# Keys and queries of each head as seven half-size products from the fourth slab on, with weight sums by GpSimd

### What is the reference?

```python
x = x + 0.5 * ffn(layernorm(x), W)        # ternary weights, x quantised to 8 bits
x = x + attn(layernorm(x))                # below
x = x + 0.5 * ffn(layernorm(x), W)

# attn: D = 2048, 16 heads of 128
q = (x @ Wq.T).reshape(b, l, H, K) * K ** (-0.5)
k = (x @ Wk.T).reshape(b, l, H, K)
v = (x @ Wv.T).reshape(b, l, H, V)
g = jax.nn.log_sigmoid(x @ Wg.T).reshape(b, l, H, K)
# for every token: S = S * exp(g) + k v^T ;  y = q S
o = layernorm(y) @ Wo.T
```

### What does the change do?

In the heads of slabs 3 to 7 (80 of 128 heads) keys and queries together, before 32 matmuls of 512 columns, become seven products of 8 matmuls with 256 columns: U gathers A11, S2, S3 and T4's product in one bank, W takes A12, V takes S1 and S4; ScalarE copies U and V out between products, VectorE adds the pieces. The gate projection stays. GpSimd forms four sums of weight blocks (128 x 1024 each) for each head, in the ring buffer and, for T4, in the output staging tile. VectorE forms four sums of the slab's activations (128 x 2048 each) before the heads. The buffer of these sums was that of the next slab's quantised rows, so these now go through a staging tile in eight halves, one in each of heads 4 to 11, and the sums for the next P1 are made after the last head.

```diff
@@ -170,7 +174,7 @@
 
     def groups(phase):
         if phase[0] == "H":
-            return 48
+            return 64 if paired(phase[1]) else 48
         if seven(phase):
             return 28
         if phase[0] == "P6":
...
@@ -379,12 +386,37 @@
             return {"A11": quarter(g, 0, 0), "A12": quarter(g, 0, 1), "A22": quarter(g, 1, 1), "S3": quarter(g, 1, 0),
                     "S1": summed(0), "S2": summed(1), "S4": summed(2)}[OPERAND[m]][:, :, cs]
 
+        X5, X3 = (lsg[:].bitcast(F16)[:, i * 256:(i + 1) * 256] for i in range(2))
+        Q = lsg[:].bitcast(F16)[:, 512:1024]
+
+        stage = ostb[:, 3072:4096]
+
+        def lq(g, half, part):
...
+        def lq(g, half, part):
+
+            return xTof(g)[:].rearrange("p (k i h s) -> p k i h s", k=2, h=2, s=256)[:, part, :, half, :]
+
+        def lsum(name):
+
+            return summed({"S2": 0, "S1": 1, "S4": 2, "S3": 3}[name])
+
+        def raw_weights(n, part, j):
+
+            return buf(n)[:, 0:6144].rearrange("p (k i c) -> p k i c", k=2, c=384)[:, part, :, j * 128:(j + 1) * 128]
+
+        def weight_sum(n, name):
+
+            if name == "T1":
+                return raw_weights(n, 0, 2).bitcast(F16)
+            at = {"T3": buf(n)[:, 6144:7168], "T2": buf(n)[:, 7168:8192],
+                  "T4": ostb[:, place(n) * 1024:(place(n) + 1) * 1024]}[name]
+            return at.bitcast(F16).rearrange("p (i c) -> p i c", c=128)
+
...
@@ -506,7 +547,9 @@
             def crossings(done):
 
                 (kind, g), b = done
-                if kind == "H" and crossed("A", g + 1) and g + 1 < NSL and 1 <= b - ahead_at(g) <= 4:
+                if kind == "H" and paired(g) and g + 1 < NSL and 0 <= b - 4 < 8:
+                    cross_half(g + 1, b - 4)
+                elif kind == "H" and crossed("A", g + 1) and g + 1 < NSL and 1 <= b - ahead_at(g) <= 4:
                     cross("A", g + 1, b - ahead_at(g) - 1)
                 if kind == "P1" and g > 0 and crossed("Y", g - 1) and b <= 1:
                     cross("Y", g - 1, 2 * b)
...
@@ -627,6 +670,27 @@
                 e.dma_start(out=s_t[q].rearrange("p (c w) -> p c w", c=4)[:, :, half * 2048:(half + 1) * 2048],
                             in_=tern8[half][:].rearrange("p (c w) -> p c w", c=4)).then_inc(*TW[half].up(q, by=16))
 
+            def weight_sums(g, h):
+
+                n = unit_of[("H", g), h]
+                b11, b12, b22 = raw_weights(n, 0, 1), raw_weights(n, 0, 2), raw_weights(n, 1, 2)
+                e.wait_ge(*landed(n))
+                e.tensor_tensor(weight_sum(n, "T3"), b22, b12, ALU.subtract).then_inc(*PD.up())
+                e.wait_ge(*PD.own())
+                e.tensor_tensor(weight_sum(n, "T1"), b12, b11, ALU.subtract).then_inc(*PD.up())
+                e.wait_ge(*PD.own())
+                e.tensor_tensor(weight_sum(n, "T2"), b22, weight_sum(n, "T1"), ALU.subtract
+                                ).then_inc(*PD.up("T2", g, h))
+
+            def last_weight_sum(g, h):
+
+                n = unit_of[("H", g), h]
+                if h < 3:
+                    e.wait_ge(*OD[place(n)].of(*slot_before["H", g][place(n)]))
+                e.wait_ge(*PD.of("T2", g, h))
+                e.tensor_tensor(weight_sum(n, "T4"), raw_weights(n, 1, 1), weight_sum(n, "T2"), ALU.subtract
+                                ).then_inc(*PD.up("T4", g, h))
+
             for b in range(4):
                 if b == 1:
                     for n in range(4):
@@ -654,8 +718,21 @@
                             tern_back(1, half)
                         for half in range(2):
                             tern_out(1, half)
+                    if paired(g - 1):
+                        weight_sums(g - 1, 0)
+                        weight_sums(g - 1, 1)
                     e.wait_ge(*VD.of("ev", ("P5", g - 2), groups(("P5", g - 2)) - 1))
                     load_x(g)
+                elif paired(g - 1):
+                    weight_sums(g - 1, 0)
+                    weight_sums(g - 1, 1)
+                if paired(g - 1):
+                    last_weight_sum(g - 1, 0)
+                    last_weight_sum(g - 1, 1)
+                    for h in range(2, H):
+                        weight_sums(g - 1, h)
+                        last_weight_sum(g - 1, h)
+                    continue
                 for h in range(H):
                     if late(h) >= g - 1:
                         cast(unit_of[("H", g - 1), h])
...
@@ -836,7 +913,57 @@
                                       now[:, h * 128:(h + 1) * 128], start=False, stop=True)
                 mm.then_inc(*TD.up("Y", g, hg, t))
 
+            def paired_heads(g):
+                phase = ("H", g)
+                xt = xTof(g)
+
+                def half(n, k, b, moving, opens):
+
+                    for i in range(8):
+                        mm = e.matmul(bank(phase, k)[:, 0:256], b[:, i, :], moving[:, i, :],
+                                      start=opens and i == 0, stop=i == 7, skip_group_check=True)
+                    return mm
+
+                for h in range(H):
+                    n = unit_of[phase, h]
+                    G, U, W, V = range(4 * h, 4 * h + 4)
+                    e.wait_ge(*landed(n))
+                    open_bank(phase, G)
+                    for ic in range(NB):
+                        mm = e.matmul(bank(phase, G), buf(n)[:, ic * 384:ic * 384 + 128],
+                                      xt[:, ic * SLAB:(ic + 1) * SLAB], start=ic == 0, stop=ic == NB - 1)
+                    mm.then_inc(*TD.up("proj", g, h, 0))
+                    open_bank(phase, U)
+                    half(n, U, raw_weights(n, 0, 1), lq(g, 0, 0), True).then_inc(*TD.up("A11", g, h))
+                    open_bank(phase, W)
+                    half(n, W, raw_weights(n, 1, 1), lq(g, 0, 1), True).then_inc(*TD.up("A12", g, h))
+                    if h > 0:
+                        post(g, h - 1)
+                    else:
+                        e.wait_ge(*VD.of("S2", "L", g))
+                    e.wait_ge(*PD.of("T2", g, h))
+                    e.wait_ge(*SD.of("X1", g, h))
+                    half(n, U, weight_sum(n, "T2"), lsum("S2"), False).then_inc(*TD.up("S2", g, h))
+                    open_bank(phase, V)
+                    half(n, V, weight_sum(n, "T1"), lsum("S1"), True).then_inc(*TD.up("S1", g, h))
+                    if h == 0:
+                        e.wait_ge(*VD.of("S3", "L", g))
+                    e.wait_ge(*SD.of("X2", g, h))
+                    half(n, U, weight_sum(n, "T3"), lsum("S3"), False).then_inc(*TD.up("S3", g, h))
+                    if h >= 4:
+                        step(g, h // 4 - 1, h % 4)
+                    if h == 0:
+                        e.wait_ge(*VD.of("S4", "L", g))
+                    e.wait_ge(*SD.of("X5", g, h))
+                    half(n, V, raw_weights(n, 1, 2), lsum("S4"), False).then_inc(*TD.up("S4", g, h))
+                    e.wait_ge(*PD.of("T4", g, h))
+                    e.wait_ge(*SD.of("X3", g, h))
+                    half(n, U, weight_sum(n, "T4"), lq(g, 1, 1), False).then_inc(*TD.up("unit", n))
+
...
@@ -992,6 +1119,41 @@
                 e.wait_ge(*VD.own())
                 e.tensor_tensor(out, a, b, op).then_inc(*VD.up(name, kind, g))
 
+            def key_sum(g, name):
+
+                before = ("P5", g - 1)
+                if name == "S1":
+                    for t in range(TPS):
+                        e.wait_ge(*XT[t].of("L", g))
+                        if not seven(before):
+                            e.wait_ge(*XT[t].of("C", g - 1))
+                if seven(before):
+                    e.wait_ge(*TD.of("fat", before, {"S1": 19, "S2": 23, "S4": 27, "S3": 27}[name]))
+                    for i in (4, 5) if name == "S3" else ():
+                        e.wait_ge(*OD[i].of(*slot_before["H", g][i]))
+                a, b, op = {"S1": (lq(g, 1, 0), lq(g, 1, 1), ALU.add),
+                            "S2": (lsum("S1"), lq(g, 0, 0), ALU.subtract),
+                            "S3": (lq(g, 0, 0), lq(g, 1, 0), ALU.subtract),
+                            "S4": (lq(g, 0, 1), lsum("S2"), ALU.subtract)}[name]
...
@@ -1071,10 +1233,43 @@
                                 E2[:].rearrange("p (t a c) -> p t a c", a=2, c=64), ALU.mult
                                 ).then_inc(*VD.up("ev", ("H", g), 3 * h + 1))
 
+            def keys_first(g, h):
+
+                k2 = kt[h % 2][:].rearrange("p (t a c) -> p t a c", a=4, c=64)[:, 0:2, 0:4:3, :]
+                e.wait_ge(*SD.of("X1", g, h))
+                e.wait_ge(*TD.of("A12", g, h))
+                e.tensor_tensor(X1[:], bank(("H", g), 4 * h + 2)[:, 0:256], X1[:], ALU.add
+                                ).then_inc(*VD.up("ev", ("H", g), 4 * h + 2))
+                e.wait_ge(*SD.of("E2", g, h))
+                e.wait_ge(*VD.own())
+                e.tensor_tensor(k2, X1[:].rearrange("p (t a c) -> p t a c", a=2, c=64),
```

(134 more changed lines are left out.)

### What did one profiled run look like?

One profiled execution on the slowest core, in us unless ns is written; L12 is line 12 of the kernel. 1 busy time (PEld: TensorE's weight loads), 2 busy tenths in 40 slices (PEclk: granted clock), 3 DMA queues, 4 the chain that ended last, 5 costly groups with the idle time before them and its releaser, 6 DMA issues.

```text
span 3356.0 us, 48231 instructions; the slowest of 8 cores (3287.9 to 3356.0 us)
## 1 busy us (share of the span) xinstructions
PE 3207.4 (96%) x17052; PEld 1531.1 (46%) x17052; DVE 2227.8 (66%) x3999; ACT 718.1 (21%) x1290; POOL 58.0 (2%) x108
## 2 busy tenths in 40 slices
PE   2999999996899999999999999999999999999999
PEld 1444544442444444444544454444544445444544
DVE  6637668564685578846787477856788477826655
ACT  5412311021210222002221122102220122212210
POOL 0000000000000000000000000000000000000000
PEclk9999999998999999999999999999999999999999
DMA  9899779699586886776585765866677754755443
GB/s 278 186 217 201 156 162 266 208 211 132 153 231 194 213 228 188 210 215 179 162 224 176 221 177 164 232 193 198 176 196 214 216 164 161 216 156 163 131 157 139
DMA packets 347644, 643.04 MB, mean 192 GB/s; under 512 B 277664, under 2 KB 277696, under 8 KB 305936
## 3 DMA queue, kind: packets, MB, share of 16 engines
q1 hardware_dynamic: 332576, 546.36, 55.3%
q0 software_dynamic: 14832, 93.58, 16.3%
HBM read 573.82 MB, written 83.89 MB: 196 GB/s over the span
## 4 chain that ended last, share of the span: by engine, by line
PE 85%; DMA 5%; DVE 4%; SPq 4%; issue 2%; ACT 0%; another core or an unknown queue 0%; DVEq 0%; ACTq 0%; POOLq 0%
PE pj L850 35%; PE pj L719 31%; PE pj L771 11%; PE pT L771 3%; DMA ring<-wh 2%; SPq L494 2%; DMA ring<-wo 1%; DVE bnL L1007 1%; SPq L483 1%; DMA fw<-fw 1%; SPq L503 1%; PE pP L822 1%; PE pY L832 1%; PE pA L801 1%; PE pY L835 1%
## 5 line engine op out<-in xcount | busy, mean ns | idle before, releaser
L850 PE MATMUL pj<-xT,ring 128*128 128x512 bf16 x6144 | 1371.7, 381 | 34.6 <-DMA ring<-wh 34.0
L719 PE MATMUL pj<-ring,xT 128*128 128x512 bf16 (+1 forms) x4864 | 1062.1, 380 | 13.9 <-DMA ring<-wo 5.7
L850 PEld LDWEIGHTS pj<-xT,ring 128*128 128x128 bf16 x6144 | 591.4, 98 | 719.1 <-issue 49.8
L719 PEld LDWEIGHTS pj<-ring,xT 128*128 128x128 bf16 (+1 forms) x4864 | 475.1, 98 | 585.1 <-issue 23.9
L1050 DVE TENSOR_TENSOR_SCAN Cs<-rest_s,lsg 128x512 f32<-128x512 bf16 x128 | 156.6, 1224 | 326.6 <-ACT lsg L1439 326.3
L771 PE MATMUL pj<-ring,xT 128*128 128x512 fp8e4 x1152 | 263.3, 379 | 1.0 <-DVE res L1206 0.9
L1436 ACT ACTIVATE lsg<-pj 128x512 f32<-128x512 f32 x128 | 76.4, 597 | 723.0 <-PE pj L850 714.9
L771 PE MATMUL pj<-ring,nb 128*128 128x512 fp8e4 x864 | 198.3, 379 | 4.8 <-DVE ost L1213 4.2
L771 PEld LDWEIGHTS pj<-ring,xT 128*128 128x128 f16 x1152 | 111.0, 98 | 134.3 <-issue 5.7
L1427 ACT CAST vy<-pY 128x512 bf16<-128x512 f32 x128 | 75.0, 586 | 437.2 <-PE pY L835 411.8
L1091 DVE TENSOR_TENSOR qt<-pj,E 128x512 bf16<-128x512 f32 x128 | 88.4, 691 | 108.4 <-PE pj L850 108.4
(11 more groups left out here) (166 smaller groups left out, 2774.9 us busy)
## 6 DMA issues: line engine op xcount, KB each, us to landing
ring<-s_h SPq DMA_DIRECT2D x102, 1536.0 KB, 7.4
ring<-s_v SPq DMA_DIRECT2D x28, 2048.0 KB, 8.4
ring<-s_o SPq DMA_DIRECT2D x28, 2048.0 KB, 10.6
ring<-s_t SPq DMA_DIRECT2D x48, 1024.0 KB, 6.7
ring<-wh POOLq DMA_DIRECT2D x26, 1536.0 KB, 19.3
ring<-s_f SPq DMA_DIRECT2D x36, 1024.0 KB, 6.1
s_h<-ring SPq DMA_DIRECT2D x16, 1536.0 KB, 19.5
out<-ost SPq DMA_DIRECT2D x92, 256.0 KB, 5.4
```

The source lines that it names most:

```text
L719: return e.matmul(bank(phase, k), xt[:, ic * SLAB + t * 128:ic * SLAB + (t + 1) * 128], buf(n)[:, ic * 512:(ic + 1) * 512], start=ic == 0, ...
L850: mm = e.matmul(bank(phase, 3 * h + j), buf(n)[:, ic * 384 + j * 128:ic * 384 + (j + 1) * 128], xt[:, ic * SLAB:(ic + 1) * SLAB], start=ic ...
```

### How fast was the old version?

| what | value |
|---|---|
| time, median of 3 | 3331.51 us (3326.12 to 3523.92) |
| profiled execution | 3357.57 us; span of its slowest core 3356.0 us |
| spans of the 8 cores | 3287.9 to 3356.0 us, granted TensorE clock 0.985 to 0.998 |
| TensorE matmuls (PE) | 3207.4 us busy, 96% of the span, 17052 matmuls |
| VectorE (DVE) | 2227.8 us, 66% |
| ScalarE (ACT) | 718.1 us, 21% |
| GpSimd (POOL) | 58.0 us, 2% |
| chain that ended last | PE 85%, DMA 5%, DVE 4%, SPq 4% |
| head projections (L850) | 6144 matmuls, 1371.7 us busy, 34.6 us idle before them |

### Faster or slower?

Slower: a run takes 14.8% more time than it did.

| | before | after |
|---|---|---|
| time, median | 3328.82 us | 3819.56 us (3795.74 to 3888.97, 4 runs) |
| ratio | | 1.148, 95% interval 1.138 to 1.158 |
| span of the slowest core, profiled | 3356.0 us | 3794.2 us |
| granted clock by core | 0.985 to 0.998 | 0.941 to 0.945 |

The kernel became 491 us slower. The ratios, and the ranges further down, leave out executions in which the cores of one half of the chip ran at a lower granted clock and took longer, as in one of the four of each kernel here.

The account below looks back on a forecast made before the run. TensorE bound the heads before; GpSimd, sharing SBUF with VectorE, was to set 13 us a head: 26 us a slab, 130 us in five, less 71 us saved, 59 us slower, about 3390 us (8 chances in 10 for 3275 to 3540).

Parts of the forecast that it names:

- TensorE bounds the heads before: Heads of the kernel before: TensorE has no gap at 11.37 us a head; matmuls of 256 columns should take 0.11 us.
- GpSimd would need 11 us a head for its sums: GpSimd's four sums of 1024 elements a partition: 5.5 us at VectorE's rate, estimated at half that rate.
- Both engines take turns at SBUF: VectorE's scan, decayed keys and queries alternate with GpSimd's sums, adding 2.6 us: 13.6 us a head, taken as 13.
- 71 us of columns are saved: TensorE in 80 heads: 28/32 of the columns remain, 0.88 us a head less, if nothing else becomes the limit.
- 20 us of waits at the starts of slabs: Slab starts: some 20 us of waits, added to 3331 less 71 us in the faster case only.
- the other side of the forecast: Faster case: GpSimd's four sums take 10.5 us or less, TensorE stays the limit, about 3280 us; over 2% faster: chance 0.08.

### Why was the prediction wrong?

The kernel became 491 us slower (3328.8 to 3819.6 us), where 59 us slower was forecast. The main cause is that GpSimd's four sums a head (2.1 to 2.4 us each) lock VectorE out of SBUF: without them, and with everything else of the change in place, the kernel took 3453 to 3461 us, and the kernel before with these sums added, which nothing reads, took 3516 to 3553 us against 3313 to 3359 (ratio 1.062).

- *TensorE bounds the heads before, 11.37 us each, and matmuls of 256 columns take 0.11 us each.* Right, for the heads with a step of the recurrence; the first four of a slab took mostly 10.4 to 10.7 us. With sums and staging out of the way, eight matmuls of 256 columns follow each other in 0.87 us, 0.109 us each.
- *GpSimd would need 11 us a head for its sums.* The estimate was too high: 2.15, 2.21, 2.35 and 2.26 us on average, 9.0 us in all. The Trainium skill, "GPSIMD Engine Reference", section "Elementwise — side-by-side cycle accounting", has 4497 ns for 2048 elements of float32, so an estimate of 2.25 us for 1024; the trace agrees. GpSimd's own rate never was the limit: in the heads of slab 5 it was busy for 118.6 of 257 us, and TensorE never waited for it.
- *Both engines take turns at SBUF, which adds 2.6 us a head to GpSimd's 11, so that GpSimd sets the length of a head at 13 us.* This is the step that failed, in its size and in who pays. It charged three VectorE instructions with their own length and laid that on GpSimd's account. What the runs show is that the waiting instruction is VectorE's, and that it waits for the rest of a sum of GpSimd whatever its own length: up to 2 us each for the decayed queries and keys (qp, kd), the scan, the differences Dl, the small sum over 8 elements, and the quantising (0.43 us became 2.15). In the kernel before with the sums added, VectorE was busy 197.65 us in 210 us of heads, against 116 in 167: it had about 2 us of slack a head and became the limit. In the changed kernel it was busy 199 of 257 us in the heads of slab 5, against 124 without sums and staging waits. Its order of work stands between ScalarE's exponentials and TensorE's banks, so its delays reach TensorE, which waited 173.7 us for VectorE's last keys and 114.9 us for ScalarE's copies.
- *The staging of the next slab was not priced at all.* This is the second thing that failed. One staging tile for eight halves makes a ring: quantise, keys, SyncE's queue, a transpose of 7.3 to 9.5 us, quantise again, once a head. With the transposes reading elsewhere, so that the quantising waited for none of them, the kernel took 3725 us in a single execution, 95 us less; without GpSimd's sums, opening the ring was worth 82 us (3453 to 3372).
- *71 us of columns are saved.* Too high by its own reading: the 7.07 us of 32 matmuls include the last one's way through the array, and from start to start they take 6.91 us. With both causes removed, heads in which TensorE is never idle went from 11.37 to 10.62 us, 0.75 us and not 0.88. And of these 0.75 us, 56 us in 75 heads, only 21 came back (837 us became 816). The rest went in small waits: a first head of a slab at a granted clock of 0.66 to 0.71, which took 12.1 to 13.0 us where slab 7's took 10.3; about 1 us in every fourth head, in which TensorE waits for VectorE's masked copy of scores; and 0.34 us in heads 1 to 3, in which two of the seven products wait for a copy that ScalarE makes behind the gate work.
- *20 us of waits at the starts of slabs, on the other side of the forecast.* Measured 64 us. The first sum of activations for the heads needs the last outputs of the slab before to be stored from its buffer; TensorE waited 40.5 us for it over four slabs, up to 10.7 us in one.

The clock is part of the price and not a further cause. Over the heads of slab 5 its mean fell from 1.00 to 0.84, where TensorE now has gaps: after 4.34 us of idle time 16 matmuls of 256 columns took 3.52 us, where 16 after no gap took 1.91. TensorE was busy 907 us in the heads of the five slabs, and 792 us for the same matmuls with both causes removed. At most 114 us came by this way; how much of it lay on the path that sets the end was not separated.

Taken away one after the other, the ring comes to 95 us (3820 to 3725) and the sums to 353 us (3725 to 3372), which leaves 43 us to the 3329 us of before. These three add up to 491 by the way they are formed, and in the other order the sums come to 366 us and the ring to 82. The kernel before itself was measured at 3329 to 3349 us beside the several runs, so the last term is no better known than to 20 us.

### What carries over to other kernels?

Idle time of GpSimd is not free. Before elementwise work goes there, count VectorE's instructions with two SBUF inputs, or fast forms, in the same stretch, and charge each with up to the length of one GpSimd instruction, however short it is itself; if VectorE's slack is smaller than that, leave the work on another engine, or (not tried here) put GpSimd's where VectorE reads PSUM. When a bottleneck's work is cut by a few per cent, follow the chain through the other engines once around: here waits of 0.3 to 1 us for copies that stood in order behind other work, and a low clock behind one wait a slab, took most of a gain of 0.75 us a head. A buffer that is halved to make room turns a transfer's latency into the period of the loop.

### What did the runs show of the hardware that was not expected?

- A VectorE sum over 8 elements a partition took 0.16 us alone and up to 2.09 us beside GpSimd (median 2.08 over five slabs of the kernel before with sums); the loss was set by GpSimd's instruction and not by VectorE's.
- The lock costs GpSimd little when its instructions follow each other: 2.12 us became up to 2.4 to 2.9 us, while VectorE's 0.68 us became 2.61.
- VectorE's moments and masked copy, and the forms with one input in PSUM, kept their time. The moments, of one SBUF input, took 0.686 us in after and in before.
- The quantising has one SBUF input too, and was held all the same: its second step, 1024 elements, went from 0.43 us to 2.15. The Trainium skill, "SBUF — State Buffer", section "Who interferes with whom", counts VectorE's 2-port modes among what contends with GpSimd; the trace agrees for this form, which passes 1024 elements in 0.43 us, where the moments take 0.69 us for 512.
